# Adding group 1's h late and transposed, and making rstd and shift on GpSimd

### Which function is being tuned?

```python
def _layernorm(x, axis=-1, eps=1e-05):
    m = jnp.mean(x, axis=axis, keepdims=True)
    v = jnp.var(x, axis=axis, keepdims=True)
    return (x - m) / jnp.sqrt(v + eps)

# N, F = 8192, 128; ALPHA = 0.1; adj is N x N, x and h are N x F, all float32
def _L0_gnn_ref(x, adj, h):
    return (1.0 - ALPHA) * (adj @ x) + ALPHA * h
x = _layernorm(x + _L0_gnn_ref(x, adj, L0_gnn_h), axis=-1)
```

### What was edited?

Group 1's half of `h` no longer comes with the other half before piece 7. It is laid out transposed on the host, loaded after piece 38, and DVE adds it, scaled, to `y_t` of group 1 before piece 41 (`add_h`); the residual that DVE makes early then covers group 0 alone, and what TensorE lays into PSUM for group 1 is `x` itself. For units 0 and 1 the rstd and the shift are made by GpSimd, in eight instructions a unit, with a power of -0.5 and a Newton step; ScalarE's square root and DVE's steps for these two units are gone, while unit 2 keeps them. GpSimd runs three such instructions at the start, whose results nobody reads. ScalarE normalises unit 0 in four pieces of one chunk, one before each of the casts of pieces 41 to 44, instead of two chunks before pieces 42 and 43. The declarations of the new tiles and semaphores are left out below.

```diff
@@ -81,7 +81,7 @@
 
 OWN_BEFORE = {0: 0, 3: 1}
 LATE_BEFORE = {9: 0, 12: 1, 15: 2, 18: 3}
-H_BEFORE = 7
+H_BEFORE, H_TURNED_AFTER = 7, HIGH - 2
 LOADS = []
 for n in range(len(PIECES)):
     if n in OWN_BEFORE:
@@ -115,11 +115,9 @@
 
 RESIDUAL_AT, LAY_AT = 9, 11
 COPY_AT = [LOW + 2, X_TO + 3]
-ROOT_AT = [LOW + 7, HIGH + 6]
-NORMALISE_AT = [LOW + 9, LOW + 10]
+NORMALISE_AT = [HIGH + 1, HIGH + 2, HIGH + 3, HIGH + 4]
 VAR_AT = [LOW + 5, HIGH + 4]
-STD_AT = [LOW + 8, HIGH + 7]
-LAST_T_AT = HIGH + 2
+ADD_H_AT, LAST_T_AT = HIGH + 1, HIGH + 2
 TURN_AT = [LOW + 4, HIGH + 3]
 
 
@@ -256,7 +269,9 @@
                     source = adj[ENDS[n] - P * columns(n):ENDS[n]].rearrange("(p w) -> p w", p=P)
                 sp.dma_start(raw_of(load), source).then_inc(landed[load], 16)
                 if load == ("adj", H_BEFORE - 1):
-                    sp.dma_start(residual[:, :], h).then_inc(h_landed, 16)
+                    sp.dma_start(residual[:, :], h_first).then_inc(h_landed, 16)
+                if load == ("adj", H_TURNED_AFTER):
+                    sp.dma_start(h_t[:, :], h_turned).then_inc(h_t_landed, 16)
             for n, (_, _, blocks) in enumerate(DIRECTS):
                 source = adj[DIRECT_ENDS[n] - P * P * blocks:DIRECT_ENDS[n]].rearrange("(p w) -> p w", p=P)
                 sp.dma_start(direct[n][:, :], source).then_inc(direct_landed[n], 16)
@@ -274,6 +289,40 @@
 
         @block.gpsimd
         def _(pool):
+            def make_rstd_and_shift(u):
+                g, cs = UNITS[u][0], chunks_of(u)
+                done = 6 * u
+
+                pool.wait_ge(var_ready[u], VARS[u])
+                nc.gpsimd.tensor_scalar(var_eps[:, g, cs], mean_var[:, g, cs, 1], EPS, None,
+                                        ALU.add).then_inc(root_steps, 1)
+
+                pool.wait_ge(root_steps, done + 1)
+                nc.gpsimd.tensor_tensor(root[:, g, cs], var_eps[:, g, cs], minus_half[:, cs],
+                                        ALU.pow).then_inc(root_steps, 1)
+
+                pool.wait_ge(root_steps, done + 2)
+                nc.gpsimd.tensor_tensor(square[:, g, cs], root[:, g, cs], root[:, g, cs],
+                                        ALU.mult).then_inc(root_steps, 1)
+
+                pool.wait_ge(root_steps, done + 3)
+                nc.gpsimd.tensor_tensor(error[:, g, cs], square[:, g, cs], var_eps[:, g, cs],
+                                        ALU.mult).then_inc(root_steps, 1)
+
+                pool.wait_ge(root_steps, done + 4)
+                nc.gpsimd.tensor_scalar(correction[:, g, cs], error[:, g, cs], -0.5, 1.5, ALU.mult,
+                                        ALU.add).then_inc(root_steps, 1)
+                nc.gpsimd.tensor_scalar(minus_means[:, g, cs], mean_var[:, g, cs, 0], -1.0, None,
+                                        ALU.mult).then_inc(root_steps, 1)
+
+                pool.wait_ge(root_steps, done + 6)
+                nc.gpsimd.tensor_tensor(rstd[:, g, cs], root[:, g, cs], correction[:, g, cs],
+                                        ALU.mult).then_inc(rstd_ready[u], 1)
+
+                pool.wait_ge(rstd_ready[u], 1)
+                nc.gpsimd.tensor_tensor(shift[:, g, cs], minus_means[:, g, cs], rstd[:, g, cs],
+                                        ALU.mult).then_inc(shift_ready[u], 1)
+
             nc.gpsimd.memset(eps_quarter[:, :], EPS / 4).then_inc(eps_ready, 1)
             nc.gpsimd.memset(identity[:, :], 0.0).then_inc(zeroed, 1)
             nc.gpsimd.memset(lift[:, :], 0.0).then_inc(lift_zeroed, 1)
@@ -288,6 +337,23 @@
                                     fill=1.0 / KEEP, base=0, pattern=[[-1, P]],
                                     channel_multiplier=1).then_inc(lift_ready, 1)
 
+            nc.gpsimd.memset(minus_half[:, :], -0.5).then_inc(minus_half_ready, 1)
+
+            pool.wait_ge(minus_half_ready, 1)
+            nc.gpsimd.tensor_scalar(unused[:, :], minus_half[:, :], -0.5, 1.5, ALU.mult,
+                                    ALU.add).then_inc(unused_steps, 1)
+
+            pool.wait_ge(unused_steps, 1)
+            nc.gpsimd.tensor_tensor(square[:, 0, :], unused[:, :], minus_half[:, :], ALU.pow).then_inc(unused_steps, 1)
+
+            pool.wait_ge(unused_steps, 2)
+            nc.gpsimd.tensor_tensor(unused[:, :], square[:, 0, :], square[:, 0, :],
+                                    ALU.mult).then_inc(unused_steps, 1)
+
+            pool.wait_ge(unused_steps, 3)
+            for u in range(2):
+                make_rstd_and_shift(u)
+
         @block.scalar
         def _(act):
             def copy_acc(g):
@@ -300,7 +366,7 @@
 
                 act.wait_ge(var_ready[u], VARS[u])
                 nc.scalar.activation(half_std[:, g, chunks_of(u)], mean_var[:, g, chunks_of(u), 1], ACT.Sqrt,
-                                     scale=0.25, bias=eps_quarter[:, :]).then_inc(half_std_ready[u], 1)
+                                     scale=0.25, bias=eps_quarter[:, :]).then_inc(half_std_ready, 1)
 
             def normalise(u, low, high):
                 g = UNITS[u][0]
@@ -321,12 +387,9 @@
                     for g in range(G):
                         if i == COPY_AT[g]:
                             copy_acc(g)
-                    for u in range(2):
-                        if i == ROOT_AT[u]:
-                            make_half_std(u)
                     if i in NORMALISE_AT:
-                        at = NORMALISE_AT.index(i) * PART
-                        normalise(0, at, at + PART)
+                        at = NORMALISE_AT.index(i)
+                        normalise(0, at, at + 1)
 
                 act.wait_ge(landed[load], 16)
                 if what == "adj" and HEAD_OVER[i] >= 0:
@@ -350,15 +413,23 @@
             def make_residual():
 
                 dve.wait_ge(h_landed, 16)
-                nc.vector.scalar_tensor_tensor(out=residual[:, :], in0=residual[:, :], scalar=ALPHA, in1=own[:, :],
+                nc.vector.scalar_tensor_tensor(out=residual[:, :], in0=residual[:, :], scalar=ALPHA,
+                                               in1=own[:, 0:C * F],
                                                op0=ALU.mult, op1=ALU.add).then_inc(residual_ready, 1)
+
+            def add_h():
+
+                dve.wait_ge(h_t_landed, 16)
+                dve.wait_ge(y_t_ready[1], 1)
+                nc.vector.scalar_tensor_tensor(out=with_h_t[:, :], in0=h_t[:, :], scalar=ALPHA / KEEP, in1=y_t[:, 1, :],
+                                               op0=ALU.mult, op1=ALU.add).then_inc(with_h_t_ready, 1)
 
             def make_last_t(part):
                 half = slice(part * HALF, (part + 1) * HALF)
 
-                dve.wait_ge(y_t_ready[1], 1)
+                dve.wait_ge(with_h_t_ready, 1)
                 dve.wait_ge(piece_used, END_OF_HALF[part] + 1)
-                nc.vector.tensor_tensor(last_t[:, half], tail[part][:, 0:HALF], y_t[:, 1, half],
+                nc.vector.tensor_tensor(last_t[:, half], tail[part][:, 0:HALF], with_h_t[:, half],
                                         ALU.add).then_inc(last_t_ready, 1)
 
             def make_stats(g, c):
@@ -382,43 +453,34 @@
             def make_rstd(u):
                 g, own_chunks = UNITS[u][0], chunks_of(u)
 
-                dve.wait_ge(half_std_ready[u], 1)
+                dve.wait_ge(half_std_ready, 1)
                 nc.vector.reciprocal(inverse[:, g, own_chunks], half_std[:, g, own_chunks]).then_inc(std_steps, 1)
 
-                dve.wait_ge(std_steps, 3 * u + 1)
+                dve.wait_ge(std_steps, 1)
                 nc.vector.scalar_tensor_tensor(out=ratio[:, g, own_chunks], in0=mean_var[:, g, own_chunks, 1],
                                                scalar=EPS, in1=inverse[:, g, own_chunks], op0=ALU.add,
                                                op1=ALU.mult).then_inc(std_steps, 1)
 
-                dve.wait_ge(std_steps, 3 * u + 2)
+                dve.wait_ge(std_steps, 2)
                 nc.vector.scalar_tensor_tensor(out=std[:, g, own_chunks], in0=ratio[:, g, own_chunks], scalar=0.25,
                                                in1=half_std[:, g, own_chunks], op0=ALU.mult,
                                                op1=ALU.add).then_inc(std_steps, 1)
 
-                dve.wait_ge(std_steps, 3 * u + 3)
+                dve.wait_ge(std_steps, 3)
                 nc.vector.reciprocal(rstd[:, g, own_chunks], std[:, g, own_chunks]).then_inc(rstd_ready[u], 1)
-
-            def make_shift(u):
-                g, own_chunks = UNITS[u][0], chunks_of(u)
-
-                dve.wait_ge(rstd_ready[u], 1)
-                nc.vector.scalar_tensor_tensor(out=shift[:, g, own_chunks], in0=mean_var[:, g, own_chunks, 0],
-                                               scalar=-1.0, in1=rstd[:, g, own_chunks], op0=ALU.mult,
-                                               op1=ALU.mult).then_inc(shift_ready[u], 1)
 
             for load in LOADS:
                 what, i = load
                 if what == "adj":
```

(33 more changed lines are left out.)

### What did one profiled run look like?

One profiled execution on the slowest core, in us unless ns is written; L12 is line 12 of the kernel. 1 busy time (PEld: TensorE's weight loads), 2 busy tenths in 40 slices (PEclk: granted clock), 3 DMA queues, 4 the chain that ended last, 5 costly groups with the idle time before them and its releaser, 6 DMA issues.

```text
span 133.4 us, 1357 instructions; the slowest of 8 cores (131.5 to 133.4 us)
## 1 busy us (share of the span) xinstructions
PE 104.6 (78%) x488; PEld 84.1 (63%) x488; DVE 89.8 (67%) x90; ACT 75.8 (57%) x69; POOL 1.1 (1%) x9
## 2 busy tenths in 40 slices
PE   0058679579375999898849878999999899979860
PEld 0035558367154788575537656888887699969860
DVE  0233638377165999496947488958976678988862
ACT  4162555480629485666465747395757657788321
POOL 3000000000000000000000000000000000000000
PEclk9999999977997799999986999999999999999999
DMA  3999999999999999999999999999999999993011
GB/s 88 166 318 253 305 349 346 339 330 346 301 365 335 324 328 326 343 325 327 348 348 323 317 349 351 316 315 348 337 333 334 319 306 326 342 319 133 3 44 39
DMA packets 8790, 38.88 MB, mean 292 GB/s; under 512 B 976, under 2 KB 1744, under 8 KB 6608
## 3 DMA queue, kind: packets, MB, share of 16 engines
q1 hardware_dynamic: 8784, 38.80, 89.6%
HBM read 38.27 MB, written 0.52 MB: 291 GB/s over the span
## 4 chain that ended last, share of the span: by engine, by line
DMA 54%; PE 17%; ACT 12%; DVE 9%; issue 4%; SPq 2%; DVEq 0%; ACTq 0%
DMA raw<-adj 54%; PE acc L483 15%; ACT head L335 11%; DVE rest L428 6%; SPq L257 2%; PE rows L534 1%; ACT normed L310 1%; DVE stats L365 1%; DVE rstd L399 0%; DVE std L394 0%; DVE ratio L389 0%; DVE mean_var L370 0%; ACT normed L345 0%; PE tail L483 0%; DVE centered L446 0%
## 5 line engine op out<-in xcount | busy, mean ns | idle before, releaser
L428 DVE TENSOR_TENSOR rest<-raw,head 128x1024 fp32r<-128x1024 f32 (+4 forms) x48 | 77.4, 1634 | 34.3 <-ACT head L335 27.0
L335 ACT CAST head<-raw 128x1024 fp32r<-128x1024 f32 (+4 forms) x48 | 65.4, 1380 | 44.3 <-DMA raw<-adj 30.4
L483 PE MATMUL acc<-head 128*128 128x512 f32 x56 | 18.0, 449 | 12.2 <-ACT head L335 12.2
L483 PEld LDWEIGHTS acc<-head 128*128 128x128 f32 x56 | 10.8, 205 | 17.5 <-ACT head L335 15.8
L483 PE MATMUL acc<-head,rest 128*128 128x512 f32 x56 | 18.8, 420 | 0.0
L483 PE MATMUL acc<-rest,head 128*128 128x512 f32 x56 | 18.2, 408 | 0.0
L483 PE MATMUL acc<-head,own_head 128*128 128x512 f32 x16 | 7.3, 545 | 10.6 <-ACT head L335 10.6
L483 PE MATMUL tail<-head,late_head 128*128 128x256 f32 x52 | 13.7, 295 | 1.2 <-ACT head L335 1.1
L483 PEld LDWEIGHTS acc<-head,rest 128*128 128x128 f32 x56 | 11.7, 209 | 2.7
L483 PE MATMUL tail<-head,late_rest 128*128 128x256 f32 x52 | 13.1, 283 | 0.0
L483 PEld LDWEIGHTS acc<-rest,head 128*128 128x128 f32 x56 | 11.3, 201 | 2.6
(11 more groups left out here) (55 smaller groups left out, 56.1 us busy)
## 6 DMA issues: line engine op xcount, KB each, us to landing
raw<-adj SPq DMA_DIRECT2D x14, 1152.0 KB, 19.3
raw<-adj SPq DMA_DIRECT2D x28, 512.0 KB, 19.3
raw<-adj SPq DMA_DIRECT2D x3, 1024.0 KB, 14.1
raw<-x_late SPq DMA_DIRECT2D x3, 512.0 KB, 18.2
own<-x_own SPq DMA_DIRECT2D x2, 256.0 KB, 7.4
residual<-h SPq DMA_DIRECT2D x1, 512.0 KB, 23.4
last_x<-x_late SPq DMA_DIRECT2D x1, 256.0 KB, 21.5
raw<-adj SPq DMA_DIRECT2D x1, 256.0 KB, 18.4
```

The costliest lines, as they stand in the source:

```text
L335: nc.scalar.copy(head_of(load), raw_of(load)).then_inc(head_ready, 1)
L428: nc.vector.tensor_tensor(rest_of(load), raw_of(load), head_of(load).bitcast(fp32), ALU.subtract).then_inc(rest_ready, 1)
L483: last = nc.tensor.matmul(bank, x_part(i, first + j), ring[:, at + cols.start:at + cols.stop], start=opens, stop=closes and ends)
```

### How fast was the old version?

| | us |
|---|---|
| time, median of 3 runs | 135.31 (134.24 to 136.27) |
| profiled execution, its own time | 135.15 |
| its span, slowest core (the 8 cores: 131.5 to 133.4) | 133.4 |
| TensorE busy | 104.6 |
| DVE busy | 89.8 |
| ScalarE busy | 75.8 |
| GpSimd busy | 1.1 |

### Did it help?

Slower: a run takes 1.6% more time than it did.

| | before | changed |
|---|---|---|
| time, median | 134.98 us (4 runs, 134.24 to 136.27) | 137.01 us (4 runs, 136.60 to 137.24) |
| span of the profiled execution, slowest core | 133.4 us | 135.0 us |
| DVE busy | 89.8 us | 88.8 us |
| GpSimd busy | 1.1 us | 11.4 us |

The ratio is 1.0159, with a 95% interval of 1.0084 to 1.0234: the changed kernel is slower, by about 2 us. The forecast was 134.4 us with a range up to 136.0. The medians above are those of the comparison, in which the kernel before ran once more.

What follows compares the result with a forecast made beforehand. The prediction took the DMA load stream to set the pace until about 122 us, then DVE's order in the last 12 us. Terms -0.90 - 1.0 + 0.7 gave about -1.2 us, 0.9 counted: 134.4 us, between 133.2 and 136.0.

Steps and rivals of the forecast that it cites:

- the price of GpSimd's chain: Seven dependent GpSimd steps a unit at 0.3 us each, estimated from a 128x128 operation of 0.29 us: 2 us a unit.
- The moment at which ScalarE comes: Unit 0's variance at 113.5 us, its shift at 115.5, about when ScalarE reaches it.
- The strongest way to slower: GpSimd steps of 1 us: unit 0's shift at 120.5, ScalarE standing from 115.3, 138.5 us; slower by over 2%: chance 0.08.
- within 2%: Whole-kernel time within 2% of the kernel before, either way: chance 0.87.
- Taking unit 1's steps off DVE: Before the last rest piece, DVE's rstd and shift steps from 125.11 to 126.01 us go: 0.90 us directly on the path.
- its slack: Unit 1's shift has some 4 us to spare, since ScalarE's work after it waits for the last matmuls.
- The late h: Half of h (256 KB) loads later, ahead of adj's last pieces; DVE's added 128x512 addition costs 0.69 us.
- The whole sum: Over the kernel's end, -0.90 - 1.0 + 0.7: about -1.2 us, of which 0.9 was counted.

### Why was the prediction wrong?

**The main cause.** The changed kernel is 1.6% slower (137.01 against 134.98 us) because the rstd and shift of unit 0, now made by GpSimd, are complete only 4.8 to 6.0 us after their first instruction starts, and the first piece of normalising stands in ScalarE's program before the cast of piece 41. ScalarE waits 1.4 to 2.8 us there, TensorE runs dry for 1.1 to 2.3 us (in a second trace of the same kernel 2.3 to 3.0 and 2.0 to 2.6), and from then on TensorE is what the end waits for. With this chain cut to two instructions (the power and the Newton step left out) and all else kept, the kernel came to 0.989 of the time before, against 1.016 and 1.019 for the changed one on two chips. With the chain whole but the pieces one place later it came to 1.0025.

**The step that failed** is the price of GpSimd's chain: "at 0.3 us a step with the handover, an estimate from it, a unit takes 2 us". It was taken from one row, a 128x128 operation that ran at the start of the kernel, when DVE did nothing. Two things were wrong with it.
- The power took 1.03 us, in the unused run at the start as in the real one. The other steps took 0.19 to 0.25 us where nothing held them. With the handovers of 0.08 us a unit's chain comes to 2.9 us without any hold; this is an estimate from these rows.
- A GpSimd instruction that met a running DVE instruction with two inputs in SBUF was held until that one ended. In the slowest core, adding the constant (1.04 us), the square (1.09), the correction (1.07) and the negated mean (0.68) ended within 0.1 us of the end of DVE's instruction. The very same correction took 0.19 us on another core, where DVE was idle. The first instruction met one on every core, because DVE's program puts a subtraction of 1.2 us right behind the variance that GpSimd waits for. In a chain of multiplications that nobody waited for, 95 of 192 were held in this way, to 0.65 to 1.29 us; the rest took 0.20.

The Trainium skill (SBUF — State Buffer, Who interferes with whom) states this rule: a DVE instruction with two SBUF inputs contends with a GpSimd instruction that reads SBUF, through a read interface that both share. The traces agree, with the 95 ends 51 to 63 ns after DVE's.

With the durations without a hold taken off each core's chain, the holds are 1.9 to 3.0 us of its 4.8 to 6.0. They are the larger error: the price without them was 0.9 us too low.

**The moment at which ScalarE comes** was not what failed. The prediction set the shift, at 115.5 us, beside a ScalarE that is free at 115.3, 1.8 us after the variance. ScalarE in fact came 2.9 to 3.7 us after it, so a chain of 2 us would have been in time, as the one of two instructions was; by the estimate above even one of 2.9 us would have been late by 0.3 us at most. But the change also moved the first piece from before piece 42 to before piece 41, and the prediction gave that no price. With the pieces one place later ScalarE still waited 0.75 to 2.0 us, but after the head of piece 41, and the ratio was 1.0025 and not 1.016.

**The clock was not in the sum at all.** Around gaps of 2.0 to 2.6 us in TensorE's work its granted clock fell to 0.50 on two of eight cores in one trace of the changed kernel and on five in the other. It never did in this stretch in the kernel before, or in the four kernels with the chain cut, the pieces one place later, unit 0 put back, or the late h alone. From the end of unit 0's variance to the end of the span the seven cores with the fall took 22.8 to 23.7 us and the nine without it 21.0 to 22.4; with the late h alone it is 21.1 to 21.7 us, and with unit 0 put back 20.7 to 21.5. On average a core that kept its clock thus lost 0.6 us against the kernel with unit 0 put back, and one that did not lost 2.3. Since the metric is the slowest core, most of the loss came by way of the clock. This is read from single traces; no run separates the fall from the idle time that precedes it.

**The strongest way to slower was named, and its path is the one that was taken**: slow GpSimd steps, ScalarE standing before its next head, heads and rests late. Its sizes were not: it put the shift 7 us after the variance (120.5 against 113.5) and the time at 138.5 us, for which it shows no sum; the shift came 5.0 to 6.1 us after, and the time was 137.0. The power was its reason, and the hold by DVE was missing. It had a chance of 0.08, as the way to over 2% slower. The measured 1.6%, with an interval of 0.8 to 2.3%, doesn't settle whether that was reached, and the 0.87 for "within 2%" holds by the measured value; but the range ended at 136.0, too low for a chain of dependent steps none of whose instructions had a row.

**What was right.** Taking unit 1's steps off DVE was said to save 0.90 us at the end. With the late h and unit 1 on GpSimd, but unit 0 as before, the kernel took 132.41 us, against 133.31 with the late h alone. That agreement is in part luck: in the traces 0.9 us are saved on DVE, but only 0.6 reach the end, since the end then waits for TensorE. Unit 1's chain (3.8 us on the slowest core) stayed within its slack. The late h was charged with 0.7 us for DVE's addition; alone it costs 0.4% (0.5 us, interval 0.03 to 0.76%). The whole sum, 1.2 us, is near what the kernel with the two instructions gave (131.40 against 132.73 us, 1.3 us), though that one leaves out most of GpSimd's work for unit 0.

**Open.** The split between the power, the holds and the fall of the clock is read from traces and was not tried by itself. Why the clock fell on some cores and not on others with a like gap (2.3 and 2.4 us on two that kept it) isn't settled. The changed kernel itself was not timed on the chip of the four kernels with something undone; its ratio was 1.016 and 1.019 in the two comparisons that it had.

### What carries over to other kernels?

Work moved to an idle engine is off the path only if its result comes before the first waiter in another engine's program; price it from rows of the same operation beside the same neighbours, not from a row at the start of the kernel. GpSimd's small instructions cost 0.20 us alone (the power 1.03) and up to the whole length of the DVE subtraction that they meet, so a chain of eight of them beside a busy DVE took 5 to 6 us, against an estimate of 2.9 us without the holds. Place the piece that waits behind work that feeds TensorE, because near the end a gap there costs itself and can cost the clock as well.

### What did the runs show of the hardware?

- A GpSimd multiplication over 128x4 took 0.197 to 0.202 us; one that started with or behind a DVE subtraction of two SBUF operands ended 51 to 63 ns after that did (95 cases), and one that started before it was not held (35 cases). The subtraction of 128x1024 itself stayed at 1.21 to 1.23 us, but for five of 100, at 1.24 to 1.27.
- GpSimd's power over 128x4 took 1.03 us, and 1.01 us over 128x2. On one of the sixteen core records it met a subtraction and took 2.11 us.
- Around gaps of 2.0 to 2.6 us in TensorE's work the granted clock was 0.50 for 3.4 us on seven of sixteen core records of the changed kernel. On core 6 the 24 matmuls of 256 columns in a stretch that held the fall took 0.193 us each on average, against 0.120 at full clock.
